# Four tiles at a time, not two, where POOL ends the layer norm of the first three units

## The chip, the cores and the metric

The kernel runs on one Trainium2 chip, on 8 cores that each compute two of the 16 graphs and do not talk to each other. The metric is the device time of the slowest core in microseconds; lower is better. Five engines work side by side, each through its own queue in program order, and wait for one another at semaphores: PE (matmuls), DVE (elementwise and reductions), ACT (activations), POOL (elementwise) and SP (issues the transfers).

## The reference, cut to what matters

```python
# x [16, 1024, 512], adj [16, 1024, 1024] (0 or 1), 8 heads of 64 columns
def layer0(x, A):                                   # W_proj, W_att, b_att
    xh = (x @ W_proj) split into 8 heads
    scores = leaky_relu(a_src[i] + a_dst[j] + b_att, 0.2), -1e30 where A == 0
    return relu(softmax(scores) @ xh)
def layer1(x, A):                                   # W, a1, a2: the same without bias and relu
    ...
def _layernorm(x, axis=-1, eps=1e-5):
    m = jnp.mean(x, axis=axis, keepdims=True)
    v = jnp.var(x, axis=axis, keepdims=True)
    return (x - m) / jnp.sqrt(v + eps)
x = _layernorm(x + layer0(x, adj))
x = _layernorm(x + layer1(x, adj))
```

## The kernel before

A core works through four **units**: layer 0 of its two graphs (units 0 and 1), then layer 1 of both (units 2 and 3). A unit has 8 heads, a head has 8 **slots**, one per tile of 128 rows, so a unit has 64 slots; slot s is step `it` = s % 8 of head s // 8. Which work is done in which slot stands in tables of numbers (`NORM`, `APPLY`, `TURN`, `PROJECT` and others); each engine walks through units, heads and slots in the same way and issues what the tables name.

The softmax is not formed directly. For a pair of nodes the sign of the sum of their scores says which branch of the leaky relu holds, so that each head needs two 0/1 masks: ACT takes the sign of the scores into `neg` (eight instructions of 128x1024 per head, `sign_tile`), DVE ands it with the adjacency (`neg`, L702) and forms the other mask by an exclusive or (`pos`, L709), in four pieces of two tiles, at steps 1, 3, 4 and 6. PE multiplies both masks with the head's values `y_parts` (L939). These values come from POOL (`y`, L382, two instructions per head), are rounded to 16 bits by ACT (L465, two per head), and what the rounding lost is put beside them by POOL for the one mask (`low_part_v`, L388) and by DVE for the other (L715). DVE reads PE's sums (`sums`, `total`, `den`, `inv`, `o`) and adds the head's result to `xs`. All of this is done for the head that comes next while PE works at the present one: in head h ACT, DVE and POOL prepare head h + 1.

A unit's layer norm is done while the next unit runs. After the last head of unit u - 1, in unit u, DVE takes the statistics of tile after tile of `xs` in the slots of `NORM` (`norm_stats`, L788, and `norm_aggregate`, L792, into `mv`); POOL makes scale and shift of them (`rstd_pair`, four short instructions: variance plus eps, minus the mean, the power -1/2, their product, L395 to L400); ACT applies scale and shift to a tile (`apply_tile`, L537) in the slots of `APPLY`, two tiles each at slots 11, 15, 22 and 30. In units 1 and 2 the normed tiles are then transposed by PE (`turn_x`, L947, from slot 13 on, every fourth slot), copied to `xT` by ACT (L474) and projected for the next layer by PE (L975, three slots behind the transposition). The last unit's norm has nothing to hide behind: it is done in pairs at the end, by the same function of POOL.

In ACT's queue the order within a slot matters: step 3 of a head issues two signs, 3 and 4, and then, in slot 11, the first two applications; signs 5, 6 and 7 come behind them. In POOL's queue of head 1 the order is: the two `y` of head 2, the first `rstd_pair`, `low_part_v`, the second `rstd_pair`; heads 2 and 3 have one `rstd_pair` behind `low_part_v`. In heads 1 of units 2 and 3 two sums of `h_sum` (L415) follow. All of POOL's and ACT's waits are on counts of a semaphore, so a wait that isn't met holds up everything behind it on that engine.

Of the kernel before, what the change touches and what calls it, by code (L numbers as in the profile page):

```python
# [22 lines left out]
fp32 = mybir.dt.float32  # L23
# [4 lines left out]
ALU = mybir.AluOpType  # L28
# [7 lines left out]
P = 128  # L36
T = N // P
# [5 lines left out]
UNITS = 2 * B  # L43
# [12 lines left out]
PAIR = 2  # L56
PAIRS = T // PAIR
# [3 lines left out]
SCORES = slice(HALF, HALF + 2 * H)  # L61
HIGH = slice(HALF + 2 * H, D + 2 * H)
ACCS = 4
ADJ_BUFS = 4
V_SIGNS = 3
G_A, G_B, G_TOP, G_ZT, G_ARGS = 1, 3, 4, 5, 6
# [3 lines left out]
def gat_two_layers(nc, x, xT_in, adjT, W0, W0T, A0, b0, W1, W1T, A1, ident_in, select_in, out):  # L70
    ctx = ExitStack()
    with ctx:
        def sb(name, shape, dt):
            return ctx.enter_context(nc.sbuf_tensor(name, shape, dt))
# [14 lines left out]
        att_blocks = [sb(f"att_blocks{l}", [P, F, 2 * H], fp32) for l in range(2)]  # L89
        column_sq = sb("column_sq", [P, F], fp32)  # L90
        score_b = sb("score_b", [P, 2, H], fp32)
        half_neg = sb("half_neg", [P, PAIR], fp32)

        xs = [sb(f"xs{g}", [P, T, D], fp32) for g in range(B)]
        mask = [sb(f"mask{g}", [P, T, N], fp8) for g in range(B)]
        adj_rows = sb("adj_rows", [P, ADJ_BUFS, N], int32)

# [35 lines left out]
        rstd = sb("rstd", [P, T], fp32)  # L133
# [3 lines left out]
        s_ps = pb("s_ps", [P, N], fp32)  # L137
        acc = [pb(f"acc{k}", [P, 512], fp32) for k in range(ACCS)]
        misc = pb("misc", [P, 512], fp32)
# [41 lines left out]
        x_in = [sem(f"x_in{g}") for g in range(B)]  # L181
        adj_in = [sem(f"adj_in{k}") for k in range(ADJ_BUFS)]
        out_stored = sem("out_stored")
# [43 lines left out]
        normed = sem("normed")  # L227
# [7 lines left out]
        rstds = sem("rstds")  # L235
# [31 lines left out]
        SUM_AT = [[s + 3 for s in HIGH_AT[0]], [36 + 3 * t for t in range(T)], *([s + 3 for s in HIGH_AT[n]] for n in (2, 3))]  # L267
        MASK = [6 + 5 * t for t in range(T)]
        X_SQUARE, X_SUM = [12, 20, 28, 36], [15, 23, 31, 39]
        NORM = [8, 9, 10, 11, 17, 18, 25, 26]  # L270
        APPLY = [11, 15, 22, 30]
        MEAN = 33
        FILL = [36, 37, 38, 39, 41, 43, 57, 58]
# [66 lines left out]
        @block.gpsimd  # L340
        def _(pool):
            def bound_h(u):

                q, l = graph(u), layer(u)
                step = 4 * u
                pool.wait_ge(guard, G_ARGS * u + G_TOP)
                if l == 0:
                    nc.gpsimd.tensor_tensor(bound_sq[:, :], d_top[:, H:H + 1], x_top[:, :], ALU.mult).then_inc(bounds, 1)
                else:
                    nc.gpsimd.tensor_scalar(bound_sq[:, :], d_top[:, H:H + 1], float(D), None, ALU.mult)\  # L350
                      .then_inc(bounds, 1)
                pool.wait_ge(bounds, step + 1)
                nc.gpsimd.tensor_scalar(bound_sq[:, :], bound_sq[:, :], SLACK / TOP ** 2, LEAST, ALU.mult, ALU.max)\
                  .then_inc(bounds, 1)
                pool.wait_ge(bounds, step + 2)
                nc.gpsimd.tensor_tensor(scale[q][:, :], bound_sq[:, :], half_neg[:, 0:1], ALU.pow).then_inc(bounds, 1)
                pool.wait_ge(bounds, step + 3)
                nc.gpsimd.tensor_scalar(bound[q][:, :], bound_sq[:, :], scale[q][:, 0:1], TOP, ALU.mult, ALU.mult)\
                  .then_inc(bounds, 1)

            def denominator_column(u):

                q = graph(u)
                pool.wait_ge(bounds, 4 * u + 4)
                nc.gpsimd.tensor_copy(h_ones[q][:, :, :, K].rearrange("p t h -> p (t h)"),
                                      bound[q][:, 0:1].to_broadcast([P, T * H])).then_inc(bounds_col, 1)

            bounds_col = sem("bounds_col")
            def scale_head(G):

                u, h = divmod(G, H)
                q = graph(u)
                if h == 0:
                    pool.wait_ge(factors, u + 1)
                    pool.wait_ge(low_copied, T * (u + 1))
                    pool.wait_ge(bounds_col, u + 1)
                if h == HEADS_HALF:
                    pool.wait_ge(high_copied, T * (u + 1))
                for k, split in ((0, lo_v), (1, lo_q)):
                    wait(pool, split, G)  # L380
                    factor = uvpq[q][:, 2 + k, :, h:h + 1].to_broadcast([P, T, KD])
                    nc.gpsimd.tensor_tensor(y[:, k], h_ones[q][:, :, h, :], factor, ALU.mult).then_inc(scaled, 1)  # L382

            def low_part_v(G):

                pool.wait_ge(rounded, 2 * G + 1)
                yp = y_parts[G % 2]
                nc.gpsimd.tensor_tensor(yp[:, 0, :, 1, :], y[:, 0], yp[:, 0, :, 0, :], ALU.subtract).then_inc(lo_v, 1)  # L388

            def rstd_pair(u, k):  # L390

                n = PAIRS * u + k
                tiles = slice(k * PAIR, (k + 1) * PAIR)
                pool.wait_ge(normed, 2 * PAIR * (n + 1))
                nc.gpsimd.tensor_scalar(rstd[:, tiles], mv[:, tiles, 1], EPS, None, ALU.add).then_inc(rstds, 1)  # L395
                nc.gpsimd.tensor_scalar(shift[:, tiles], mv[:, tiles, 0], -1.0, None, ALU.mult).then_inc(rstds, 1)
                pool.wait_ge(rstds, 4 * n + 1)
                nc.gpsimd.tensor_tensor(rstd[:, tiles], rstd[:, tiles], half_neg[:, :], ALU.pow).then_inc(rstds, 1)
                pool.wait_ge(rstds, 4 * n + 3)
                nc.gpsimd.tensor_tensor(shift[:, tiles], shift[:, tiles], rstd[:, tiles], ALU.mult).then_inc(rstds, 1)  # L400

            def sum_tile(u, t):

                q = graph(u)
                if t == 0:
                    return
                pool.wait_ge(low_copied, T * u + t + 1)
                pool.wait_ge(high_copied, T * u + t + 1)
                if t == 1:
                    wait(pool, mean_ps, u)  # L410
                else:
                    pool.wait_ge(summed, (T - 1) * u + t - 1)
                total = h_sum[:, :].rearrange("p (h o) -> p h o", h=H)
                first = h_ones[q][:, 0, :, 0:K] if t == 1 else total
                nc.gpsimd.tensor_tensor(total, first, h_ones[q][:, t, :, 0:K], ALU.add).then_inc(summed, 1)  # L415

            nc.gpsimd.memset(half_neg[:, :], -0.5).then_inc(setup_pool, 1)
            pool.wait_ge(setup_pool, 1)
            bound_h(0)
            denominator_column(0)  # L420
            scale_head(0)
            low_part_v(0)

            for u in range(UNITS):
                prep, ends = u + 1 < UNITS, u > 0
                for h in range(H):
                    G = H * u + h
                    ahead = h < H - 1 or prep
                    if ahead:
                        if h == H - 1:  # L430
                            denominator_column(u + 1)
                        scale_head(G + 1)
                    if ends and h == 1:
                        rstd_pair(u - 1, 0)
                    if ahead:
                        low_part_v(G + 1)
                    if ends and 1 <= h < PAIRS:
                        rstd_pair(u - 1, h)
                    for it in range(T):
                        if unit_job(SUM_AT, u, T * h + it) is not None:  # L440
                            sum_tile(*unit_job(SUM_AT, u, T * h + it))
                    if prep and h == H - 2:
                        bound_h(u + 1)

            for k in range(PAIRS):
                rstd_pair(UNITS - 1, k)

        @block.scalar
        def _(act):
# [81 lines left out]

            def apply_tile(u, t):

                if t % PAIR == 0:
                    act.wait_ge(rstds, 4 * (PAIRS * u + t // PAIR + 1))
                x_t = xs[graph(u)][:, t, :]
                nc.scalar.activation(x_t, x_t, ACT.Identity, bias=shift[:, t:t + 1], scale=rstd[:, t:t + 1])\  # L537
                  .then_inc(applied, 1)
# [25 lines left out]
            for u in range(UNITS):  # L564
                prep, ends = u + 1 < UNITS, u > 0
# [33 lines left out]
        def _(dve):  # L599
# [117 lines left out]
            def read_acc(G, it):  # L717

                n, a, b = acc_group(G, it)
                if it != b - 1:  # L720
# [4 lines left out]
                nc.vector.tensor_tensor(sums[:, a:b],  # L725
                                        acc[n % ACCS][:, 0:(b - a) * W2].rearrange("p (t k c) -> p t k c", k=2, c=KD),
                                        factor.to_broadcast([P, b - a, 2, KD]), ALU.mult).then_inc(acc_read, 1)
# [169 lines left out]
        def _(pe):  # L897
# [26 lines left out]
            def attend(G, it):  # L924

                bank, first, _ = acc_group(G, it)
                if it == first:
                    wait(pe, acc_read, bank - ACCS + 1)
                if it == 0:
# [3 lines left out]
                for k, edge in enumerate((pos[G % 2], neg[G % 2])):  # L933
                    for t in range(T):
# [3 lines left out]
                        for part in range(PARTS):  # L938
                            last = nc.tensor.matmul(acc[bank % ACCS][:, at:at + KD], edge[:, t, cols],  # L939
                                                    y_parts[G % 2][:, k, t, part],  # L940
# [204 lines left out]
```

## Time and profile before

| | us |
|---|---|
| time, median of 3 runs | 563.43 (562.12 to 564.48) |
| profiled execution, its own time | 560.46 |
| its span, slowest core | 558.6 |
| spans of the eight cores | 556.7 to 558.6 |
| PE busy | 461.3 (83% of the span) |
| DVE busy | 452.2 (81%) |
| ACT busy | 366.5 (66%) |
| POOL busy | 212.9 (38%) |

The profile is of one execution, on its slowest core; span is from the first to the last instruction. Busy shares are means over stages with different limits. The chain that ended last, followed back from the end, lies on DVE for 44% of the span, on PE for 40%, on ACT for 7% and on POOL for 2%. PE's first product of head 1, slot 8, begins at 214.05 us in unit 1, at 333.16 in unit 2 and at 452.52 in unit 3; the stretches that the prediction speaks of lie behind these times.

### The profile page before, as it was taken

To read this page: it belongs to the slowest core of one execution; us is meant where nothing else is said; L and a number is where in the kernel's file an instruction comes from. 1 tells how busy PE (TensorE), PEld (TensorE's weight loads), DVE (VectorE), ACT (ScalarE), POOL (GpSimd) and SP (SyncE) were. 2 spreads that over 40 slices of the span, in tenths; PEclk is the share of its full clock that TensorE was granted. 3 is DMA by queue.
4 is the path that set the end of the run, shared out by engine and by line. 5 is a ranking of instruction groups with operands and counts; after the bars stand their busy time and mean duration, and the time that the engine had idled before them with its cause. 6 is when DMAs were issued, how large, how long until landed. Compare 5 with 4: busy or idle time off the path is not lost.

```text
span 558.6 us, 19892 instructions; the slowest of 8 cores (556.7 to 558.6 us)
## 1 busy us (share of the span) xinstructions
PE 461.3 (83%) x8982; PEld 418.4 (75%) x8982; DVE 452.2 (81%) x764; ACT 366.5 (66%) x496; POOL 212.9 (38%) x213
## 2 busy tenths in 40 slices
PE   1973699999987957899979897999979896788680
PEld 1851598997877947798879796998979796777680
DVE  0019778775997779998997999998988999999995
ACT  0255365875763596899783859798767579777604
POOL 0005255323245342445212747543216536452203
PEclk9995699999997869899998989999989898888795
DMA  7606971112022000000000000000000002110003
GB/s 219 223 1 187 299 270 40 43 37 76 2 90 65 4 1 4 1 4 2 2 3 2 3 2 2 2 4 2 3 2 4 2 2 77 40 40 2 3 4 150
DMA packets 11012, 26.84 MB, mean 48 GB/s; under 512 B 1200, under 2 KB 3376, under 8 KB 10672
## 3 DMA queue, kind: packets, MB, share of 16 engines
q1 hardware_dynamic: 9824, 23.92, 13.2%
q10 hardware_dynamic: 1104, 1.64, 1.0%
q8 instruction: 71, 1.16, 0.9%
q14 instruction: 13, 0.11, 0.1%
HBM read 21.37 MB, written 4.19 MB: 46 GB/s over the span
## 4 chain that ended last, share of the span: by engine, by line
DVE 44%; PE 40%; ACT 7%; issue 4%; DMA 2%; POOL 2%; ACTq 0%; POOLq 0%; DVEq 0%
PE acc L939 19%; DVE neg L702 10%; DVE pos L709 8%; PE wide L975 7%; DVE xs L781 5%; PE misc L962 4%; ACT neg L457 4%; DVE sums L725 4%; DVE total L735 3%; PE wide L962 3%; DVE o L750 3%; DMA neg<-in_W0T 2%; DVE y_parts L715 2%; PE acc L975 1%; DVE xs L764 1%
## 5 line engine op out<-in xcount | busy, mean ns | idle before, releaser
L457 ACT ACTIVATE neg<-s_ps,sd 128x1024 fp8e4<-128x1024 f32 x253 | 267.3, 1122 | 52.0 <-PE s_ps L912 52.0
L939 PE MATMUL acc<-y_parts,pos 128*128 128x65 f16 x4096 | 185.0, 198 | 33.4 <-DVE pos L709 24.5
L939 PEld LDWEIGHTS acc<-y_parts,pos 128*128 128x128 fp8e4 x4096 | 164.1, 101 | 53.0 <-DVE pos L709 26.6
L939 PE MATMUL acc<-y_parts,neg 128*128 128x65 f16 x4096 | 182.8, 198 | 0.0
L939 PEld LDWEIGHTS acc<-y_parts,neg 128*128 128x128 fp8e4 x4096 | 157.8, 101 | 0.0
L382 POOL TENSOR_TENSOR y<-h_ones,uvpq 128x520 f32<-128x520 f32 x64 | 90.8, 1427 | 102.2 <-DVE y_parts L715 81.1
L709 DVE TENSOR_TENSOR pos<-neg,mask 128x512 int32<-128x512 int32 x128 | 112.9, 882 | 2.9
L702 DVE SCALAR_TENSOR_TENSOR neg<-neg,mask 128x512 int32<-128x512 int32 x128 | 100.6, 786 | 17.1 <-ACT neg L457 16.7
L725 DVE TENSOR_TENSOR sums<-acc,uvpq 128x390 f32<-128x390 f32 (+1 forms) x97 | 49.0, 505 | 34.8 <-PE acc L939 34.6
L388 POOL TENSOR_TENSOR y_parts<-y,y_parts 128x520 f16<-128x520 f32 x32 | 40.9, 1279 | 79.5 <-ACT y_parts L465 79.5
L537 ACT ACTIVATE xs<-xs,shift,rstd 128x512 f32<-128x512 f32 x32 | 24.3, 811 | 31.6 <-POOL shift L400 31.6
L975 PE MATMUL wide<-weight,xT 128*128 128x272 f32 x160 | 44.0, 421 | 0.4 <-ACT weight L501 0.4
L465 ACT ACTIVATE y_parts<-y 128x520 f16<-128x520 f32 x64 | 41.6, 651 | 3.6 <-POOL y L382 3.5
L415 POOL TENSOR_TENSOR h_sum<-h_sum,h_ones 128x512 f32<-128x512 f32 x24 | 34.6, 1442 | 12.4 <-ACT h_ones L489 11.0
L962 PE MATMUL wide<-weight,xT 128*128 128x256 f32 x128 | 36.1, 431 | 0.0
L975 PEld LDWEIGHTS wide<-weight,xT 128*128 128x128 f32 x160 | 30.6, 202 | 5.9 <-issue 0.5
L395 POOL TENSOR_SCALAR rstd<-mv 128x2 f32<-128x2 f32 x16 | 7.8, 488 | 69.7 <-DVE mv L792 44.8
L912 PE MATMUL s_ps<-sT,select 128*128 128x512 bf16 x64 | 20.8, 408 | 16.1 <-ACT neg L457 8.9
L781 DVE SCALAR_TENSOR_TENSOR xs<-h_mean,empty,xs 128x512 f32<-128x512 f32 x32 | 33.1, 1036 | 0.1
L735 DVE TENSOR_TENSOR total<-sums 128x520 f32<-128x520 f32 (+1 forms) x35 | 29.5, 844 | 0.9
L962 PEld LDWEIGHTS wide<-weight,xT 128*128 128x128 f32 x128 | 26.8, 219 | 4.0
L603 DVE TENSOR_REDUCE x_tops<-s_ps 128x1 f32<-128x256 f32 x4 | 1.7, 425 | 33.7 <-PE s_ps L999 33.7
(113 smaller groups left out, 432.3 us busy)
## 6 DMA issues: line engine op xcount, KB each, us to landing
adj_rows<-in_adjT SPq DMA_DIRECT2D x16, 512.0 KB, 8.2
xs<-in_x SPq DMA_DIRECT2D x8, 512.0 KB, 8.2
out_x<-xs SPq DMA_DIRECT2D x8, 512.0 KB, 2.7
xT<-in_xT SPq DMA_DIRECT2D x4, 512.0 KB, 12.2
xs<-in_xT SPq DMA_DIRECT2D x4, 512.0 KB, 14.5
weight<-in_W SPq DMA_DIRECT2D x3, 512.0 KB, 17.9
neg<-in_W0T ACTq DMA_DIRECT2D x1, 1024.0 KB, 10.9
adj_rows<-in_W1T SPq DMA_DIRECT2D x1, 1024.0 KB, 6.6
```

The lines of the kernel that those rows point to most:

```text
L382: nc.gpsimd.tensor_tensor(y[:, k], h_ones[q][:, :, h, :], factor, ALU.mult).then_inc(scaled, 1)
L388: nc.gpsimd.tensor_tensor(yp[:, 0, :, 1, :], y[:, 0], yp[:, 0, :, 0, :], ALU.subtract).then_inc(lo_v, 1)
L457: nc.scalar.activation(neg[G % 2][:, t, :], s_ps[:, :], ACT.Sign, bias=sd[graph(u)][:, t, H + h:H + h + 1], saturate=False).then_inc(signe ...
L465: nc.scalar.activation(y_parts[G % 2][:, k, :, 0, :], y[:, k], ACT.Copy).then_inc(rounded, 1)
L702: nc.vector.scalar_tensor_tensor(n32, n32, SIGN_TO_EDGE, m32, ALU.logical_shift_right, ALU.bitwise_and).then_inc(neg_made, 1)
L709: nc.vector.tensor_tensor(p32, n32, m32, ALU.bitwise_xor).then_inc(edges, 1)
L725: nc.vector.tensor_tensor(sums[:, a:b], acc[n % ACCS][:, 0:(b - a) * W2].rearrange("p (t k c) -> p t k c", k=2, c=KD), factor.to_broadcast ...
L735: nc.vector.tensor_tensor(total[:, tiles, :], s[:, tiles, 0, :], s[:, tiles, 1, :], ALU.add)\
L781: nc.vector.scalar_tensor_tensor(x_t, h_mean[q][:, :], empty[q][:, t, :], x_t, ALU.mult, ALU.add)\
L939: last = nc.tensor.matmul(acc[bank % ACCS][:, at:at + KD], edge[:, t, cols], y_parts[G % 2][:, k, t, part], start=(t == 0 and part == 0), ...
L962: last = nc.tensor.matmul(high_bank(u)[:, 0:HALF], xT_rooms[u][:, t, k, :], weight[layer(u)][:, k, HIGH], start=(k == 0), stop=(k == F - 1))
L975: last = nc.tensor.matmul(low_bank(u, t)[:, cols], xT_rooms[u][:, t, k, :], weight[layer(u)][:, k, cols], start=(k == 0), stop=(k == F - 1))
```

## The change

In the first three units POOL ends the norm for four tiles at a time. `rstd_pair(u, k)` becomes `rstd_tiles(u, tiles, n)`, which takes any range of tiles; in heads 1 and 2 (`NORM_HEADS`) it is issued once each, behind `low_part_v`, for tiles 0 to 3 and 4 to 7. Before there were four calls, one of them ahead of `low_part_v` in head 1. The statistics of tiles 6 and 7 move from slots 25 and 26 (head 3) to slots 19 and 20 (head 2). ACT waits once per four tiles, ahead of tiles 0 and 4; the slots in which it applies stay as they are. The last unit is done in pairs as before.

```diff
-        NORM = [8, 9, 10, 11, 17, 18, 25, 26]
+        NORM = [8, 9, 10, 11, 17, 18, 19, 20]
...
-            def rstd_pair(u, k):
-
-                n = PAIRS * u + k
-                tiles = slice(k * PAIR, (k + 1) * PAIR)
-                pool.wait_ge(normed, 2 * PAIR * (n + 1))
+            def rstd_tiles(u, tiles, n):
+
+                pool.wait_ge(normed, 2 * (T * u + tiles.stop))
...
-                    if ends and h == 1:
-                        rstd_pair(u - 1, 0)
                     if ahead:
                         low_part_v(G + 1)
-                    if ends and 1 <= h < PAIRS:
-                        rstd_pair(u - 1, h)
+                    if ends and h in NORM_HEADS:
+                        k = NORM_HEADS.index(h)
+                        rstd_tiles(u - 1, slice(k * QUAD, (k + 1) * QUAD), 2 * (u - 1) + k)
...
-                if t % PAIR == 0:
-                    act.wait_ge(rstds, 4 * (PAIRS * u + t // PAIR + 1))
+                if u < UNITS - 1 and t % QUAD == 0:
+                    act.wait_ge(rstds, 4 * (2 * u + t // QUAD + 1))
```

POOL's queue in head 1 of unit 1, before (`y` are the values of head 2, `y_parts` is `low_part_v`, `mv` holds mean and variance):

```order
L382 TENSOR_TENSOR y<-h_ones,uvpq 128x520 [waits lo_q]
L395 TENSOR_SCALAR rstd<-mv 128x2 [waits normed]
L396 TENSOR_SCALAR shift<-mv 128x2
L398 TENSOR_TENSOR rstd<-rstd,half_neg 128x2 [waits rstds]
L400 TENSOR_TENSOR shift<-shift,rstd 128x2 [waits rstds]
L388 TENSOR_TENSOR y_parts<-y,y_parts 128x8x65 [waits rounded]
```

And now, the same place:

```order
L384 TENSOR_TENSOR y<-h_ones,uvpq 128x520 [waits lo_q]
L390 TENSOR_TENSOR y_parts<-y,y_parts 128x8x65 [waits rounded]
L395 TENSOR_SCALAR rstd<-mv 128x4 [waits normed]
L396 TENSOR_SCALAR shift<-mv 128x4
L398 TENSOR_TENSOR rstd<-rstd,half_neg 128x4 [waits rstds]
L400 TENSOR_TENSOR shift<-shift,rstd 128x4 [waits rstds]
```

`low_part_v` has moved ahead of the group, the group is four wide, and the second group of head 1, which stood behind `low_part_v`, is gone.

DVE's queue in head 2 of unit 1, from the second piece of the masks on, before:

```order
L702 SCALAR_TENSOR_TENSOR neg<-neg,mask 128x512 [waits signed]
L709 TENSOR_TENSOR pos<-neg,mask 128x512 [waits neg_made]
L702 SCALAR_TENSOR_TENSOR neg<-neg,mask 128x512 [waits signed]
L715 TENSOR_TENSOR y_parts<-y,y_parts 128x8x65 [waits rounded]
L709 TENSOR_TENSOR pos<-neg,mask 128x512 [waits neg_made]
```

And now:

```order
L703 SCALAR_TENSOR_TENSOR neg<-neg,mask 128x512 [waits signed]
L789 BN_STATS stats<-xs 128x6
L793 BN_AGGR mv<-stats 128x2 [waits normed]
L710 TENSOR_TENSOR pos<-neg,mask 128x512 [waits neg_made]
L703 SCALAR_TENSOR_TENSOR neg<-neg,mask 128x512 [waits signed]
L716 TENSOR_TENSOR y_parts<-y,y_parts 128x8x65 [waits rounded]
L789 BN_STATS stats<-xs 128x6
L793 BN_AGGR mv<-stats 128x2 [waits normed]
L710 TENSOR_TENSOR pos<-neg,mask 128x512 [waits neg_made]
```

The two statistics that stood in head 3 stand here, each between a `neg` and its `pos`. ACT's queue keeps its order and loses two of its four waits per unit.

## Rows read from the trace of the kernel before

**Rows 1.** Chain that ended last, in order of time: start, length (us), what.
```profile
223.18 0.05 ACT xs L537
...
225.73 0.69 DVE neg L702
...
230.77 0.82 PE acc L939 x20
...
457.27 0.58 POOL rstd L395
...
552.48 0.22 POOL rstd L395
...
553.98 0.81 ACT xs L537
```

**Rows 2.** Timeline, ACT: start, length, engine, line, operation, [idle before <-releaser].
```profile
216.26 0.65 ACT L465 ACTIVATE y_parts<-y 128x520 f16<-128x520 f32 x1
...
223.18 1.52 ACT L537 ACTIVATE xs<-xs,shift,rstd 128x512 f32<-128x512 f32 x2 [2.74 <-POOL shift L400]
...
241.40 1.52 ACT L537 ACTIVATE xs<-xs,shift,rstd 128x512 f32<-128x512 f32 x2
242.80 0.60 ACT L474 ACTIVATE xT<-misc 128x512 f32<-128x512 f32 x1
...
478.93 1.52 ACT L537 ACTIVATE xs<-xs,shift,rstd 128x512 f32<-128x512 f32 x2 [4.18 <-POOL shift L400]
```

**Rows 3.** Timeline, POOL, head 1 of unit 1.
```profile
220.87 0.58 POOL L395 TENSOR_SCALAR rstd<-mv 128x2 f32<-128x2 f32 x1 [6.51 <-DVE mv L792]
...
223.11 1.13 POOL L388 TENSOR_TENSOR y_parts<-y,y_parts 128x520 f16<-128x520 f32 x1
```

**Rows 4.** Timeline, DVE, head 1 of unit 1, then heads 1 to 3 of unit 3.
```profile
217.40 0.70 DVE L735 TENSOR_TENSOR total<-sums 128x520 f32<-128x520 f32 x1
...
220.60 0.18 DVE L792 BATCH_NORM_AGGREGATE mv<-stats 128x2 f32<-128x6 f32 x1
...
223.01 0.69 DVE L788 BATCH_NORM_STATS2 stats<-xs 128x6 f32<-128x512 f32 x1
223.73 0.18 DVE L792 BATCH_NORM_AGGREGATE mv<-stats 128x2 f32<-128x6 f32 x1
...
225.73 0.69 DVE L702 SCALAR_TENSOR_TENSOR neg<-neg,mask 128x512 int32<-128x512 int32 x1 [0.95 <-ACT neg L457]
...
226.95 1.56 DVE L709 TENSOR_TENSOR pos<-neg,mask 128x512 int32<-128x512 int32 x1
...
463.35 1.66 DVE L709 TENSOR_TENSOR pos<-neg,mask 128x512 int32<-128x512 int32 x1
...
468.00 1.56 DVE L750 SCALAR_TENSOR_TENSOR o<-total,bound,inv 128x512 f32<-128x512 f32 x1
...
485.23 0.64 DVE L702 SCALAR_TENSOR_TENSOR neg<-neg,mask 128x512 int32<-128x512 int32 x1
```

**Rows 5.** Timeline, POOL and DVE, head 2 of unit 1.
```profile
232.22 1.14 POOL L388 TENSOR_TENSOR y_parts<-y,y_parts 128x520 f16<-128x520 f32 x1 [2.78 <-ACT y_parts L465]
...
232.47 1.44 DVE L735 TENSOR_TENSOR total<-sums 128x520 f32<-128x520 f32 x1
```

**Rows 6.** Timeline, POOL: the power -1/2, one and two elements per partition.
```profile
419.83 0.57 POOL L356 TENSOR_TENSOR scale<-bound_sq,half_neg 128x1 f32<-128x1 f32 x1
...
552.96 0.71 POOL L398 TENSOR_TENSOR rstd<-rstd,half_neg 128x2 f32<-128x2 f32 x1
```

**Rows 7.** Timeline, DVE and PE, head 2 of unit 1.
```profile
237.29 0.17 DVE L792 BATCH_NORM_AGGREGATE mv<-stats 128x2 f32<-128x6 f32 x1
...
240.29 1.56 DVE L709 TENSOR_TENSOR pos<-neg,mask 128x512 int32<-128x512 int32 x1
...
244.88 2.08 PE L975 MATMUL wide<-weight,xT 128*128 128x272 f32 x8
```

**Rows 8.** Timeline, PE, a projection in unit 2.
```profile
349.88 2.94 PE L975 MATMUL wide<-weight,xT 128*128 128x272 f32 x8
```

## What was predicted

> **What bounds the kernel now.** No engine is the bound by its busy time alone, so I read first the chain of work that ended last, in order of time, and look for the places where it changes engine. In head 1 of unit 1 it leaves DVE behind the second statistic, runs through POOL's four short instructions for tiles 0 and 1 and through ACT, which applies them, and by ACT's next sign back to DVE's `neg` at 225.73; at 230.77 it goes on to PE [rows 1]. In unit 3 it passes POOL in the same way at 457.27 [rows 1], and in unit 2 as well. So three times in the run the end of the kernel hangs on the moment at which ACT gets the scale and shift of its first pair.
>
> Then I read each engine's timeline at that place. ACT stands still there for 2.74 us in unit 1 [rows 2], and for less in units 2 and 3, where it arrives later; of the later pairs only those of unit 3 wait, 4.18 us at the third [rows 2]. Ahead of its first group POOL sat idle for 6.51 us, waiting for DVE [rows 3]. What limits this place is thus not POOL's time but its latency, behind DVE's statistics and ahead of ACT. The change takes 24 short instructions from POOL, and since POOL waits for DVE on both sides of them, I cost that at nothing. In the view of waits PE waits for DVE's `pos` and for DVE's half of `y_parts`, never for POOL's half, so an earlier POOL half gains nothing either.
>
> **The change part by part.** Each term is per unit, for units 1, 2 and 3.
>
> (a) The first group needs four statistics in place of two. The aggregate of tile 1 ends at 220.60 + 0.18 = 220.78, that of tile 3 at 223.73 + 0.18 = 223.91 [rows 4]: POOL starts 3.13 us later. Units 2 and 3 show the same spacing. ACT's three further signs for the next head, 5, 6 and 7, are queued behind the two applications of the first pair, and DVE's third `neg` waits for sign 5. It already waited 0.95 us for it [rows 4], so there is no slack to absorb a delay. In unit 1 PE's transposition of tile 0 waits as well. Term: +3.1, +3.1, +3.1.
>
> (b) POOL's `y_parts` subtraction moves ahead of the statistics. It ran at 223.11 [rows 3]; now it runs as soon as ACT has rounded, at 216.26 + 0.65 = 216.91 [rows 2]. There it lies beside DVE's `total` at 217.40, which takes 0.70 us alone [rows 4]. One head later the trace has exactly this pair: POOL's instruction ends at 232.22 + 1.14 = 233.36, and `total`, issued at 232.47, takes 1.44 us and ends 0.55 us behind it [rows 5]. So in unit 1 `total` would end at 216.93 + 1.14 + 0.55 = 218.62, not 218.10, and everything up to the aggregate follows: +0.5. In units 2 and 3 ACT rounds later against DVE, so that a later instruction than `total` takes the hit, and nearly all of it: +0.7. Bounds: 0, if DVE gets in first, and 0.74, the whole stretch of that row. The Trainium skill, "SBUF — State Buffer", section "Who interferes with whom", says that DVE instructions with two SBUF inputs and GpSimd's reads exclude each other for a whole instruction, and that the order of issue decides who waits. The row agrees with the first half; by the second half the hit could fall on POOL instead, and the sum below would be 1.9 us smaller.
>
> (c) The group itself. Before it took 2.31 us from POOL's start to ACT's (220.87 to 223.18, [rows 1, 3]), stretched by DVE running beside it. In the last unit, with DVE idle, it takes 1.50 us (552.48 to 553.98, [rows 1]). Behind the fourth statistic DVE has one `pos` left and then idles, so I take the first instruction at its 0.58 [rows 3], 0.36 over its 0.22 when quiet, and the rest at the quiet pace: 1.50 + 0.36 = 1.86. The power takes 0.57 us for one element per partition and 0.71 for two [rows 6]; if that goes on at 0.14 an element, four cost 0.28 more. 2.14 in place of 2.31: -0.2, between -0.8 (all quiet, no slope) and +0.3.
>
> (d) What comes back. POOL's large instructions, when they fall beside DVE's, stretch those; the ones behind the group now partly fall into DVE's longer wait. In unit 1 the first `y` of the next head runs while DVE waits, so that `pos` at 226.95 shrinks from 1.56 to about 0.70, which `total` takes for the same number of elements [rows 4]: -0.9. The second `y` still follows DVE's `y_parts` and stretches what it did. In units 2 and 3 two sums of `h_sum` stand between group and `y`, so POOL's large work begins at about the old time while DVE resumes some 3 us later, in the middle of it; on the path to PE nearly nothing is won in unit 2: -0.1. In unit 3 the path stays on DVE, and `o` comes free of POOL (1.56 at 468.00 [rows 4]): -0.9. At the far end all stretching behind the group vanishes. DVE has two such instructions there in unit 1, three up to PE in unit 2 and five in unit 3; at 0.96 each, the most that one loses (1.66 at 463.35 [rows 4], less 0.70), that is 1.9, 2.9 and 4.8. The near end is 0.
>
> First group: 3.1 + 0.5 - 0.2 - 0.9 = 2.5; 3.1 + 0.7 - 0.2 - 0.1 = 3.5; 3.1 + 0.7 - 0.2 - 0.9 = 2.7. Together +8.7.
>
> (e) The second group waits for tiles 6 and 7, now in slots 19 and 20. In unit 1 the aggregate of tile 5 ends at 237.29 + 0.17 = 237.46, and the `pos` behind slot 20's statistic begins at 240.29 [rows 7]. In between stand `neg`, `pos`, `neg` and `y_parts`, and now also two statistics of 0.69 + 0.18 each [rows 4], less some 0.3 us in which DVE waited: 240.29 + 1.74 - 0.3 = 241.7. With the 2.1 of (c), POOL ends at about 243.8 to 243.9. ACT reaches the third pair at 241.40 [rows 2] and now stands there 2.5 us. Behind it in ACT's queue is the copy of `xT` that PE's projection at 244.88 [rows 7] needs; it ended at 242.80 + 0.60 [rows 2], so 1.5 us of that are covered and 1.0 is not, or a little more if the power grows. From 230.77 on [rows 1] the chain of unit 1 is PE up to the end of head 3, so this goes to the end. Taken +1.2 in units 1 and 2. DVE's 1.74 us of statistics that move from head 3 to head 2 are covered there, since the third `pos` of head 2 (1.56 at 240.29 [rows 7]) is no longer stretched by POOL's `y`, which comes after the group. In unit 3 DVE is the path in both heads, so the move itself sums to nothing, but ACT starts the third pair about as much later as POOL, some 3.7 us behind 478.93 [rows 2]. Two applications and two signs, 3.6 us, come before DVE's `neg` at 485.23 [rows 4], which leaves 2.7 of cover; the rest, 0.9 or so, is taken. Term: +1.2, +1.2, +0.9, bounds 0 and 2.5 each.
>
> (f) PE's rate. Behind a stall in unit 2 PE's matmuls run slower for a while: the projection at 349.88 takes 2.94 us [rows 8], that of rows 7 in unit 1 2.08. In unit 1 PE now stands still for over 5 us at the transposition, but it has two tiles of work between that and slot 16 in which to come back. Taken 0, bound +0.9.
>
> Sum: 8.7 + 3.3 = **+12.0 us**. The profiled execution took 560.46 us (span 558.6 and 1.9 around it) and becomes 572.5. It is 3 us under the median of 563.43, which thus becomes **575.4**. The bounds added up, with (b), (e) at 0 and (c), (d) at their far ends: 3 x (3.1 - 0.8) - 9.6 = -2.7; at the other end 3 x (3.1 + 0.74 + 0.3) + 7.5 + 0.9 = +20.8.
>
> **Rivals.** 1: the second group is covered. ACT has small waits for PE in heads 2 and 3 of units 1 and 2 that can take up its lag, and in unit 3 the third pair's wait may stay hidden; with a little more of (d), +6 to +7: 570. For it: ACT waited 4.18 us there [rows 2] without the chain passing it. Against: PE's projection has only 1.5 us of cover. 2: ACT's lag becomes the bound in heads 2 to 4, and PE runs slower behind a stall in each unit: (e) at 2.5, (f) in units 1 and 3: 8.7 + 7.5 + 1.8 = +18: 581. Against it: ACT waits for PE once a head, so lag is worked off. 3: the waits are paid back, every stretched DVE instruction behind the group falls free and the group runs quiet; the lower bound above, -2.7: 561. Against it: (a) alone is 9.4. 4: faster. If ACT's later start were taken up by waits that DVE has anyway, (a) to (c) would cost nothing and (d) would stay in full, -9.6: 554. It decides at DVE's wait for sign 5, which must grow by less than DVE gets back. Against it stands the chain itself, which runs through the first pair in all three units [rows 1], and that DVE's wait is only 0.95 us long now [rows 4].
>
> **How the numbers follow.** Forecast 0.62 (+8 to +16 us); rival 1 0.17; rival 2 0.12; rival 3 0.05; rival 4 0.04. The time is the forecast's, 575.4. The range reaches from 569.0 to 581.0: the forecast, most of rival 1 and half of rival 2, about 0.82. A measurement of this kernel tells about 0.5% from no change, here 2.8 us: slower 0.91, same 0.05, faster 0.04.
>
> **What would show it.** In the profile after: ACT's wait at the first pair grows by about 3 us in each of the three units (to some 6, 4 and 4 us) and DVE's wait for sign 5 to about 4; a new wait of ACT of 2 to 3 us at the third pair in units 1 and 2; `total` or `neg` beside POOL's `y_parts` in head 1 at about 1.3 us; PE's transposition waiting over 5 us in unit 1. The prediction is wrong if the chain no longer passes POOL in head 1, or if DVE's wait for ACT there stays near 1 us.

## The result and the profile after

The changed kernel takes 573.13 us (median of 4 runs, 571.73 to 573.20); the kernel before, run beside it on the same chip, 563.20 us (562.12 to 564.48). The ratio is 1.0169, with a 95% interval of 1.0143 to 1.0196: 8 to 11 us slower, where 12.0 were forecast. The profiled execution took 573.2 us, with a span of 571.2 on its slowest core. Some executions of these kernels are slower as a whole, at a lower granted clock; every ratio here is of the other executions alone, against those of the kernel before on the same chip.

The page after, busy time of each engine and the shares of the chain that ended last:

```profile
PE 459.6 (80%) x8951; PEld 420.5 (74%) x8982; DVE 448.6 (79%) x764; ACT 365.8 (64%) x496; POOL 194.9 (34%) x189
...
DVE 45%; PE 36%; ACT 8%; issue 5%; DMA 3%; POOL 2%; ACTq 0%; POOLq 0%; DVEq 0%
```

POOL executes 24 instructions fewer, and the span is longer: its busy time was never the limit. The view of waits after says where the time went (engine, line, waited for: us in total, times, longest us):

```profile
ACT xs L538 <- POOL shift L400: 49.3, 10, 17.2
DVE neg L703 <- ACT neg L456: 27.8, 28, 4.3
...
PE misc L948 <- ACT xs L538: 10.6, 2, 6.1
```

In the kernel before the same three were 31.6, 16.7 and 2.5 us. ACT waits longer for the scale and shift, DVE for ACT's signs, PE's transposition for the applied tile. The chain that ended last after, head 1 of unit 1 (start, us, what), against [rows 1]:

```profile
226.30 0.19 DVE mv L793
...
226.57 0.58 POOL rstd L395
...
227.46 1.02 POOL rstd L398
...
229.50 0.80 ACT xs L538
230.30 1.01 ACT neg L456
...
231.33 0.69 DVE neg L703
...
235.50 0.82 PE acc L940 x20
```

It is the chain of before, starting at the fourth aggregate instead of the second. The timeline of DVE after (start, us, engine, line, operation, [idle before <-releaser]), unit 1, then unit 2, against [rows 4]:

```profile
219.40 1.27 DVE L736 TENSOR_TENSOR total<-sums 128x520 f32<-128x520 f32 x1
...
223.17 0.18 DVE L793 BATCH_NORM_AGGREGATE mv<-stats 128x2 f32<-128x6 f32 x1
...
226.30 0.18 DVE L793 BATCH_NORM_AGGREGATE mv<-stats 128x2 f32<-128x6 f32 x1
...
231.33 0.69 DVE L703 SCALAR_TENSOR_TENSOR neg<-neg,mask 128x512 int32<-128x512 int32 x1 [4.28 <-ACT neg L456]
...
232.55 0.68 DVE L710 TENSOR_TENSOR pos<-neg,mask 128x512 int32<-128x512 int32 x1
...
342.14 0.99 DVE L739 TENSOR_SCALAR den<-total 128x8 f32<-128x8 f32 x1
...
353.58 1.47 DVE L703 SCALAR_TENSOR_TENSOR neg<-neg,mask 128x512 int32<-128x512 int32 x1 [4.27 <-ACT neg L456]
...
358.39 0.74 DVE L751 SCALAR_TENSOR_TENSOR o<-total,bound,inv 128x512 f32<-128x512 f32 x1
```

POOL after, the same two places, against [rows 3]:

```profile
218.98 1.14 POOL L390 TENSOR_TENSOR y_parts<-y,y_parts 128x520 f16<-128x520 f32 x1 [2.62 <-ACT y_parts L464]
226.57 0.58 POOL L395 TENSOR_SCALAR rstd<-mv 128x4 f32<-128x4 f32 x1 [6.45 <-DVE mv L793]
...
227.42 1.05 POOL L398 TENSOR_TENSOR rstd<-rstd,half_neg 128x4 f32<-128x4 f32 x1
...
350.95 1.18 POOL L415 TENSOR_TENSOR h_sum<-h_sum,h_ones 128x512 f32<-128x512 f32 x1
352.30 1.18 POOL L415 TENSOR_TENSOR h_sum<-h_sum,h_ones 128x512 f32<-128x512 f32 x1 [0.17 <-POOL h_sum L415]
353.44 1.06 POOL L384 TENSOR_TENSOR y<-h_ones,uvpq 128x520 f32<-128x520 f32 x1
```

DVE's wait for sign 5 is 4.28 us, before 0.95. Behind it POOL has a lead: in unit 2 two sums and a `y` run from 350.95 to 354.50, for the most part while DVE stands still until 353.58. ACT after, against [rows 2]:

```profile
228.78 1.52 ACT L538 ACTIVATE xs<-xs,shift,rstd 128x512 f32<-128x512 f32 x2 [6.36 <-POOL shift L400]
...
248.83 1.52 ACT L538 ACTIVATE xs<-xs,shift,rstd 128x512 f32<-128x512 f32 x2 [2.59 <-POOL shift L400]
...
351.03 1.52 ACT L538 ACTIVATE xs<-xs,shift,rstd 128x512 f32<-128x512 f32 x2 [5.25 <-POOL shift L400]
...
494.39 1.52 ACT L538 ACTIVATE xs<-xs,shift,rstd 128x512 f32<-128x512 f32 x2 [5.41 <-POOL shift L400]
```

The wait at 248.83 is the new one, for the second group of four. PE after, its transposition and the projection behind that wait, against [rows 7]:

```profile
229.74 1.08 PE L948 MATMUL misc<-ident,xs 128*128 128x128 f32 x4 [6.08 <-ACT xs L538]
...
250.93 1.38 PE L976 MATMUL wide<-weight,xT 128*128 128x272 f32 x5 [1.16 <-issue]
```

To compare kernels without the scatter between cores, the experiments use one mark, the start of DVE's `o`, which comes once a head: the us from the one at the end of head 0 to the one at the end of head 4 of a unit (heads 1 to 4), median of the eight cores of the profiled execution.

| kernel | unit 1 | unit 2 | unit 3 |
|---|---|---|---|
| before | 56.75 | 59.08 | 56.47 |
| after | 60.93 | 61.78 | 58.53 |
| after minus before | +4.18 | +2.70 | +2.06 |
| first group of four alone | 59.59 | 60.53 | 58.16 |
| second group of four alone | 58.56 | 61.66 | 57.43 |
| statistics moved alone | 57.59 | 60.49 | 57.39 |
| after, applications behind signs 5 to 7 | 60.94 | 61.67 | 56.60 |
| after, those and transpositions late | 58.52 | 59.65 | 56.71 |
| after, group ahead of `y_parts` | 60.32 | 63.08 | 59.27 |
| after, applications behind sign 5 | 60.41 | 61.43 | 57.97 |
| after, POOL held | 61.59 | 63.75 | 60.77 |
| before, applications behind sign 5 | 55.93 | 56.98 | 54.99 |

The three differences of after add up to 8.9 us of the 8 to 11. Where a kernel is compared by the ratio, its us are that share of the kernel before.

### The profile page after: what moved, and what is told of

Read it like the earlier page. It is cut to its first block, busy times and chain, and to the rows that moved or that the text cites. A ratio compares the mean times of both kernels' runs of the same rounds, so it can differ in the third digit from the quotient of the medians.

```text
span 571.2 us, 19837 instructions; the slowest of 8 cores (562.4 to 571.2 us)
## 1 busy us (share of the span) xinstructions
PE 459.6 (80%) x8951; PEld 420.5 (74%) x8982; DVE 448.6 (79%) x764; ACT 365.8 (64%) x496; POOL 194.9 (34%) x189
## 3 DMA queue, kind: packets, MB, share of 16 engines
q8 instruction: 71, 1.16, 0.9%
## 4 chain that ended last, share of the span: by engine, by line
DVE 45%; PE 36%; ACT 8%; issue 5%; DMA 3%; POOL 2%; ACTq 0%; POOLq 0%; DVEq 0%
PE acc L940 17%; DVE neg L703 10%; DVE pos L710 7%; PE wide L976 7%; ACT neg L456 5%; DVE xs L782 5%; PE misc L963 4%; DVE sums L726 4%; DVE total L736 3%; DMA weight<-in_W 3%; DVE o L751 3%; DVE y_parts L716 2%; PE wide L963 2%; DVE stats L789 2%; DVE den L739 1%
## 5 line engine op out<-in xcount | busy, mean ns | idle before, releaser
L940 PEld LDWEIGHTS acc<-y_parts,pos 128*128 128x128 fp8e4 x4096 | 166.0, 101 | 45.5 <-DVE pos L710 19.6
L384 POOL TENSOR_TENSOR y<-h_ones,uvpq 128x520 f32<-128x520 f32 x64 | 89.6, 1405 | 124.2 <-DVE y_parts L716 99.3
L710 DVE TENSOR_TENSOR pos<-neg,mask 128x512 int32<-128x512 int32 x128 | 105.7, 826 | 2.9
L390 POOL TENSOR_TENSOR y_parts<-y,y_parts 128x520 f16<-128x520 f32 x32 | 39.6, 1238 | 94.2 <-ACT y_parts L464 94.2
L976 PE MATMUL wide<-weight,xT 128*128 128x272 f32 x160 | 42.7, 411 | 3.3 <-issue 2.3
L976 PEld LDWEIGHTS wide<-weight,xT 128*128 128x128 f32 x160 | 29.8, 196 | 8.8 <-issue 3.6
L913 PE MATMUL s_ps<-sT,select 128*128 128x512 bf16 x33 | 13.6, 419 | 25.5 <-ACT neg L456 9.8
L736 DVE TENSOR_TENSOR total<-sums 128x520 f32<-128x520 f32 (+1 forms) x35 | 30.9, 884 | 0.9
L963 PEld LDWEIGHTS wide<-weight,xT 128*128 128x128 f32 x128 | 25.5, 208 | 3.5
L395 POOL TENSOR_SCALAR rstd<-mv 128x4 f32<-128x4 f32 (+1 forms) x10 | 4.4, 439 | 66.4 <-DVE mv L793 41.8
```

The source lines that it names most:

```text
L710: nc.vector.tensor_tensor(p32, n32, m32, ALU.bitwise_xor).then_inc(edges, 1)
L736: nc.vector.tensor_tensor(total[:, tiles, :], s[:, tiles, 0, :], s[:, tiles, 1, :], ALU.add)\
L963: last = nc.tensor.matmul(high_bank(u)[:, 0:HALF], xT_rooms[u][:, t, k, :], weight[layer(u)][:, k, HIGH], start=(k == 0), stop=(k == F - 1))
L976: last = nc.tensor.matmul(low_bank(u, t)[:, cols], xT_rooms[u][:, t, k, :], weight[layer(u)][:, k, cols], start=(k == 0), stop=(k == F - 1))
```

## The experiments

**The change in parts.** Theory: the first group of four carries most of the cost, the second the rest, the place of the statistics nothing. Rival: the moved statistics, which lengthen head 2 on DVE.

The first group alone (tiles 4 to 7 in pairs as before, their statistics in slots 25 and 26 again):

```
-NORM_HEADS = (1, 2)
+NORM_GROUPS = {1: slice(0, 4), 2: slice(4, 6), 3: slice(6, 8)}
...
-        NORM = [8, 9, 10, 11, 17, 18, 19, 20]
+        NORM = [8, 9, 10, 11, 17, 18, 25, 26]
...
+                    if ends and h in NORM_GROUPS:
+                        rstd_tiles(u - 1, NORM_GROUPS[h], 3 * (u - 1) + h - 1)
```

> Only the first group is of four (tiles 0 to 3, behind low_part_v); tiles 4, 5 and 6, 7 are ended in pairs and their statistics stand in slots 17, 18, 25, 26 as before. Theory (ACT's first pair waits for four statistics and holds up the signs behind it): head 1 of each unit gets longer by 2.7 to 2.9 us, of which units 2 and 3 win back 1 to 1.4 in head 2, so about +6 us against the kernel before. Rival (the second group, or the statistics moved into head 2, carry the loss): at most +2.

Measured: ratio 1.0089 (1.0068 to 1.0111), +5.0 us. The units cost 2.8, 1.5 and 1.7 us more, 6.0 together, against the 2.5, 3.5 and 2.7 of the prediction: units 2 and 3 come out cheaper.

The second group alone (pairs in head 1 as before, tiles 4 to 7 in head 2, statistics in slots 19 and 20), and the statistics moved alone in the kernel before:

```
+                    if ends and h == 1:
+                        rstd_tiles(u - 1, slice(0, 2), 3 * (u - 1))
                     if ahead:
                         low_part_v(G + 1)
...
+                    if ends and h == 1:
+                        rstd_tiles(u - 1, slice(2, 4), 3 * (u - 1) + 1)
+                    if ends and h == 2:
+                        rstd_tiles(u - 1, slice(4, 8), 3 * (u - 1) + 2)
```
```
-        NORM = [8, 9, 10, 11, 17, 18, 25, 26]
+        NORM = [8, 9, 10, 11, 17, 18, 19, 20]
```

> Only the second group is of four (tiles 4 to 7, statistics in slots 17 to 20); tiles 0 to 3 are ended in two pairs as before. Theory: ACT waits some 2.5 us at the third pair in units 1 and 2, of which PE's projection feels 1.0 to 1.4 each, and unit 3 next to nothing: +2 to +3.5 us against the kernel before. Rival (the second group carries the loss): +7 or more.

> The kernel before with the last two statistics in slots 19 and 20 and nothing else changed; POOL still works in pairs, the last in head 3. Theory: DVE's work is only moved from head 3 to head 2, where it has room in units 1 and 2: within 1 us of the kernel before, ACT's wait at the third pair not longer than now. Rival (the masks of head 3 come late because two statistics stand between neg and pos): +3 us or more, with PE waiting for pos at the start of head 3.

Measured: 1.0055 (1.0038 to 1.0072), +3.1 us, and 1.0022 (1.0006 to 1.0037), +1.2 us. By the table the move alone lengthens the units by 0.8, 1.4 and 0.9 us, part of which comes back elsewhere, and the wait for four tiles adds 1.0, 1.2 and 0. The move was not free, as step (e) took it to be. The two parts are not independent: by the ratios they make 8.1 us of the 9.5, by the table 11.3 against 8.9.

**What hangs on the first pair.** In the changed kernel, the first two applications put behind signs 5 to 7:

```
-        APPLY = [11, 15, 22, 30]
+        APPLY = [14, 15, 22, 30]
```

> The changed kernel with the first pair applied in slot 14 in place of 11, that is behind signs 5, 6 and 7 in ACT's queue; POOL and DVE are as in the changed kernel. Theory (the signs behind the waiting application carry the cost): DVE's wait for sign 5 in head 1 falls from 4.3 us to under 1, only PE's transposition still waits in unit 1; 5 to 8 us faster than the changed kernel, +2 to +5 against the kernel before. Rival (POOL's earlier low_part_v stretching DVE, or the wider group itself): still +8 or more.

Measured: 1.0122 (1.0102 to 1.0143), +6.9 us: less was won than expected. PE and DVE in unit 1 of this kernel:

```profile
229.68 1.09 PE L948 MATMUL misc<-ident,xs 128*128 128x128 f32 x4 [7.33 <-ACT xs L538]
...
225.66 0.68 DVE L703 SCALAR_TENSOR_TENSOR neg<-neg,mask 128x512 int32<-128x512 int32 x1
...
233.77 0.43 DVE L726 TENSOR_TENSOR sums<-acc,uvpq 128x260 f32<-128x260 f32 x1 [1.30 <-PE acc L940]
```

DVE's `neg` no longer waits, but PE's transposition waits 7.33 us and DVE then waits for PE. Units 1 and 2 stay where they were: in unit 1 head 1 shortens from 17.9 to 14.0 us, and head 2 grows from 13.3 to 16.9. Unit 3, which has no transposition, is back at 56.60. So two paths lead from the first application. (The transposition was not released by itself.) Both released, with the transpositions of tiles 0 and 1 later too:

```
-        TURN = [13 + 4 * t for t in range(T)]
+        TURN = [16, 18, *(13 + 4 * t for t in range(2, T))]
-        APPLY = [11, 15, 22, 30]
+        APPLY = [14, 15, 22, 30]
```

> The changed kernel, with both things that hang on the first application released: the first applications go behind signs 5 to 7 (slot 14), and PE's transpositions of tiles 0 and 1 go from slots 13 and 17 to 16 and 18 (their projections from 16 and 20 to 19 and 21). Theory: the first group costs time by these two paths alone, and behind signs 5 to 7 alone nothing was won in units 1 and 2 because the transposition still waited. Then units 1 and 2 (60.93 and 61.78 us from head 1 to head 4 in the changed kernel, 56.75 and 59.08 before) lose most of their excess, to within 1.5 us of before each, unit 3 is at 56.5 as with the signs alone, and the run is 1 to 4 us over the kernel before: a ratio of 1.002 to 1.007. Rival: ACT's applications and copies come too late for PE's projections in any slot, or DVE's added statistics themselves cost it: units 1 and 2 stay over 60 us and the ratio over 1.010.

Measured: 1.0035 (1.0017 to 1.0052), 563.17 us: four fifths of the loss against the unedited kernel before is gone. Units 2 and 3 came out as expected, 0.6 and 0.2 us over before, unit 1 a little above with 1.8. What the change costs once both paths are free needs the kernel with pairs and the same two edits beside it:

> The kernel before (pairs), with the same two releases: first applications behind signs 5 to 7, transpositions of tiles 0 and 1 in slots 16 and 18. Theory: already before the change the first pair was on the path in all three units (head 1 takes 15.1 to 16.1 us where its neighbours take 13.3); with both ways free head 1 shortens by 1 to 1.5 us a unit and the later heads give back part of it to ACT's lag: -1 to -4 us, a ratio of 0.993 to 0.998. Rival: head 1 is bound by DVE's two more statistics and not by the wait, or the lag is paid in full one head later: within 0.5 us of before.

Measured: 0.9973 (0.9958 to 0.9988), 560.39 us, 1.5 us faster by the ratio: units 2 and 3 won 1.1 and 0.5 us and unit 1 lost 2.0, as its head 3 now takes 16.4 us where before it took 13.3. With both paths free in both kernels, the ratios differ by 0.0062, so the change still costs 3.5 us of its 9.5. The wait at the first pair, by these two paths, is thus the cause of some 6 us. The 3.5 that stay are near the 3.1 of the second group alone, which these edits leave as it is; that they are the same was not shown.

**Sign 5 alone ahead.** Slot 12 in place of 11, first in the kernel before, then in the changed one:

```
-        APPLY = [11, 15, 22, 30]
+        APPLY = [12, 15, 22, 30]
```

> The kernel before, with the first two applications in slot 12, so that ACT makes sign 5 for the next head ahead of them. Theory: DVE's wait for sign 5 (0.95 us in the profile of before) hangs on the applications and goes; in unit 3 all of it is won (-0.5 to -1), in units 1 and 2 at most what PE's transposition in slot 13 leaves: together -0.5 to -2 us, a ratio of 0.996 to 0.999. Rival: the two paths end within some 0.2 us of each other in units 1 and 2 and the wait only moves to sign 6 or to the transposition, in unit 3 to PE: within 0.3 us of before.

> The changed kernel with the first two applications in slot 12, behind sign 5 (what took 4 us off the kernel before). Theory of two paths: DVE's third neg no longer waits, its fourth still waits for signs 6 and 7 behind the applications, and PE's transposition in slot 13 waits in units 1 and 2 as before. Then units 1 and 2 gain little, at most 1 us each on the changed kernel's 60.93 and 61.78, and unit 3, which has no transposition, 1 to 2: a ratio of 1.011 to 1.014. Rival: the third neg was all that held head 1, and sign 5 ahead is worth as much as with pairs: -4 us, 1.010 or less.

Measured: the kernel before becomes 557.41 us, 0.9912 (0.9883 to 0.9940), 4.9 us faster by the ratio and faster than both kernels: more than expected. In unit 2 DVE gets from `total` to the resumed `neg` in 7.31 us, 8.34 in the kernel before, and its next `pos` takes 0.68 us, 1.66 before; the expectation counted the wait alone. DVE in unit 2 of that kernel:

```profile
343.63 0.68 DVE L702 SCALAR_TENSOR_TENSOR neg<-neg,mask 128x512 int32<-128x512 int32 x1
...
346.16 1.29 DVE L702 SCALAR_TENSOR_TENSOR neg<-neg,mask 128x512 int32<-128x512 int32 x1 [0.16 <-ACT neg L457]
```

The third `neg` has lost its wait and the fourth gets one of 0.16 us only. With the group of four the same edit gives 1.0121 (1.0106 to 1.0136), as expected, though unit 3 won only 0.6 us: there the fourth `neg` still waits 3.7 us in each unit, and in units 1 and 2 the transposition too, 6.86 and 4.38 us.

**Steps (b) and (d).** The group ahead of `y_parts` again, in the changed kernel:

```
+                    if ends and h == 1:
+                        rstd_tiles(u - 1, slice(0, QUAD), 2 * (u - 1))
                     if ahead:
                         low_part_v(G + 1)
```

> The changed kernel, with POOL's group for tiles 0 to 3 put ahead of its y_parts in head 1 again (one step of the change undone: the order). Theory, step (b): POOL's y_parts beside DVE's total and den costs 0.57 us in unit 1 and 0.83 in units 2 and 3, all of it ahead of the first group. Then total goes back from 1.27 to 0.70 us and den from 0.99 to 0.17, POOL's group starts 0.5 to 0.8 us earlier, and the run is 1 to 2.2 us shorter than the changed kernel: a ratio of 1.013 to 1.015 to the kernel before in place of 1.017. Rival: y_parts, now run behind the group and followed by the sums of h_sum and by y, pushes these into DVE's work, which loses there what it won: 1.017, no gain.

Measured: 1.0177 (1.0143 to 1.0211), no gain, as the rival has it. `total` in unit 1 is back at 0.70 us and unit 1 is 0.6 us shorter, but units 2 and 3 are 1.3 and 0.7 longer. The chain in unit 2 of this kernel:

```profile
351.95 1.54 DVE neg L704
353.50 1.49 DVE y_parts L717
...
358.67 3.44 PE wide L977 x8
```

POOL has lost the lead that `y_parts` ahead of the group gave it, DVE's `y_parts` takes 1.49 us, and PE's projection behind the stall takes 3.44 us in place of 1.91. The reverse test: in the changed kernel POOL is held behind its first group until ACT's sign 5.

```
                         rstd_tiles(u - 1, slice(k * QUAD, (k + 1) * QUAD), 2 * (u - 1) + k)
+                        if h == 1:
+                            pool.wait_ge(signed, signs_by_act(G + 1, 6))
```

> The changed kernel, in which POOL, behind the first group of four in head 1, waits for ACT's sign 5 before it goes on with the sums of h_sum and y. DVE waits for the same sign, so POOL's large instructions start together with DVE's work and no longer run in DVE's wait (in unit 2 of the changed kernel the two sums and the first y ran from 350.95 to 354.50, and DVE resumed at 353.58). Theory: step (d) of the prediction was mis-sized in units 2 and 3, since POOL's lead in that wait takes the stretch off DVE's pos, o and xs behind it. Without the lead o is back at 1.5 us in unit 2, unit 2 grows from 61.78 to 63.2 us or more, unit 3 from 58.53 to 59.5 or more, unit 1 by 0.5 to 0.9: +2.5 to +4.5 us on the changed kernel, a ratio of 1.021 to 1.025 to the kernel before. Rival: the time won in units 2 and 3 comes from elsewhere (ACT and PE working off what waited), and POOL's place does not matter: 1.017.

Measured: 1.0253 (1.0231 to 1.0276), which is 4.7 us above the changed kernel by the two ratios; the units grow by 0.7, 2.0 and 2.2 us. DVE and PE in unit 2:

```profile
355.97 1.67 DVE L712 TENSOR_TENSOR pos<-neg,mask 128x512 int32<-128x512 int32 x1
...
360.52 1.62 DVE L753 SCALAR_TENSOR_TENSOR o<-total,bound,inv 128x512 f32<-128x512 f32 x1
...
360.65 0.40 PE L942 MATMUL acc<-y_parts,pos 128*128 128x65 f16 x4 [2.65 <-DVE pos L712]
360.86 1.07 PE L942 MATMUL acc<-y_parts,neg 128*128 128x65 f16 x16
361.74 3.19 PE L978 MATMUL wide<-weight,xT 128*128 128x272 f32 x8
```

`pos` and `o` are stretched again, here and on core 3, and from the resumed `neg` to PE's `acc` takes 6.89 us (353.76 to 360.65) where the changed kernel took 4.95. POOL's lead in DVE's wait is what gave time back in units 2 and 3. The projection is stretched here, but on five of the eight cores, core 3 among them, it kept its 2.08 us behind the same wait of 2.65 us.

## Why the prediction was right, and where a size was off

Marks in the profiled executions give each step its own number, in us for units 1, 2 and 3.

| step | predicted | measured | how |
|---|---|---|---|
| (a) four statistics | 3.1, 3.1, 3.1 | 3.13 each | aggregates at 223.17 and 226.30 |
| (b) `y_parts` ahead | 0.5, 0.7, 0.7 | 0.57, 0.82, 0.82 | `total` 1.27 - 0.70; `den` 0.99 - 0.17 |
| (c) the group | -0.2 each | -0.1 each | 226.57 to 228.78 is 2.21, before 2.31 |
| (d) given back on the path | -0.9, -0.1, -0.9 | -0.9, -1.1, -2.2 | see below |
| (f) PE's rate | 0 | 0, -1.3, 0 | see below |
| (e) second group | 1.2, 1.2, 0.9 | 1.2, 1.1, 0.5 | waits of PE; the rest of unit 3 |
| sum | 3.7, 4.7, 3.6 | 3.9, 2.6, 2.1 | table of heads: 4.2, 2.7, 2.1 (unit 3 by construction) |

**(a) to (c)** held. From `total` to the resumed `neg` took 8.33 us before and 11.93 after in unit 1 (219.40 to 231.33), 12.18 in unit 2: +3.6 and +3.8. The power of four elements took 1.05 us, 0.17 an element and not 0.14. The order of issue was as taken: POOL's `y_parts` at 218.98 came first, and `total` at 219.40 paid. In unit 2 the hit fell on `den`, as the step said a later instruction: 0.99 us for 8 elements per partition. This agrees with the Trainium skill, "SBUF — State Buffer", section "Who interferes with whom", which counts a `tensor_scalar` in a two-port mode among those that can contend with GpSimd.

**(d), units 2 and 3, is the step that was mis-sized.** The prediction put it: "on the path to PE nearly nothing is won in unit 2: -0.1", since POOL's work would begin at about the old time and DVE resume "in the middle of it". The two sums and the first `y`, which took 1.4 to 1.6 us beside DVE before, took 1.06 to 1.18; the sums were over when DVE resumed, and the `y` had just begun. The resumed `neg` was stretched (1.47), but the two `pos` and `o` took 0.68, 0.69 and 0.74 us, before 1.66, 1.45 and 1.55. The truth lies between the value taken and the far end of that step's range. From `neg` to PE's `acc` takes 4.95 us in unit 2 (353.58 to 358.53), where before it took 6.00. In unit 3 DVE takes 8.18 us from the resumed `neg` to the first `neg` of the next head (476.52 to 484.70) where it took 10.40.

**(f) had the wrong sign in unit 2.** Before, PE stood still for 2.77 us ahead of that `acc`, and its matmuls behind were slow; after, it waited 0.84 us. PE before, then after:

```profile
348.78 0.40 PE L939 MATMUL acc<-y_parts,pos 128*128 128x65 f16 x4 [2.77 <-DVE pos L709]
```
```profile
358.53 0.30 PE L940 MATMUL acc<-y_parts,pos 128*128 128x65 f16 x4 [0.84 <-DVE pos L710]
```

The chain in unit 2 before:

```profile
348.78 1.28 PE acc L939 x20
350.06 2.75 PE wide L975 x8
```

and after:

```profile
358.53 0.82 PE acc L940 x20
359.35 1.91 PE wide L976 x8
```

That is 4.03 us against 2.73, or -1.3. The windows over the projection (from:to and length in us, busy us of PE, PEld, DVE, ACT and POOL, granted clock, DMA share, GB/s), before and after:

```profile
349.80:352.80 3.00, 3.00 (x18) 2.36 (x16) 2.93 (x4) 0.00 (x0) 1.40 (x1) 0.70 0.00 0
```
```profile
359.20:361.20 2.00, 2.00 (x17) 1.59 (x14) 1.97 (x3) 0.79 (x2) 1.13 (x1) 1.00 0.00 0
```

A granted clock of 0.70 of 2.4 GHz is part of the stretch at the lower level of 1.2 GHz; after, all of it is at the upper. So it is on all cores: by the timeline this projection takes 2.93 to 3.65 us on the eight before, and 2.08 on each after. That the shorter wait is the reason is not shown: with POOL held, PE waited 2.65 us on every core, and on five of them the projection ran at the upper level. What decides the clock there stays open.

PE was at the lower level for a while after as well, behind its wait of 6.08 us in unit 1 (four groups of 16 matmuls at 1.03 to 1.08 us in place of 0.68), but came back ahead of the projection, as (f) argued there, on six of the eight cores; on cores 0 and 1 that projection took 2.50 us at a granted clock of 0.81.

**(e)** held in size where it said: ACT waited 2.59 us in unit 1 at the third pair, PE 1.16 and 1.12 us ahead of the projection behind it. (The row names no releaser; ACT's copy ended at 250.83, and PE went on at 250.93.) In unit 3 the third pair waited 5.41 us, and the chain passes POOL's second group there too, at 492.87; by what is left of that unit it cost half of what was taken. That its moved statistics sum to nothing was wrong on its own (+1.2 us on the time), and hidden in the changed kernel: over the first group alone, the second adds 1.3, 1.3 and 0.4 us, about what its waits make. The forecast was 2.1 to 2.5 us too high (the time rose by 9.9 by the medians, 9.5 by the ratio). Of the 12.0 the steps as measured leave 8.6: (d) and (f) take off 3.6 us and (e) 0.5, and the small excesses of (a) to (c) put back 0.7. That the time came out another 1 us nearer to the forecast is luck: it lies outside the heads that the sum counts. In the profiled execution head 6, which the prediction leaves out, takes 17.9 us in units 1 and 2 on the slowest core, and 16.5 before.

The signs named in the prediction came, ACT's wait at the first pair in units 2 and 3 larger than named (5.25 us, not some 4). Rivals 1 to 4 fell: the second group was not covered, PE was not slower behind its stalls in every unit, and the chain still runs through POOL's first group in all three units. But rival 1's little more of (d) did come, and more than a little.

## To carry to other kernels

A latency between three engines costs by what is queued behind its end; list all of it, since releasing one path (the signs) gained nothing in units 1 and 2 while another (the transposition) is as late. Before work is batched, look for the one instruction that the stalled engine needs next and put it ahead of the batch: here one sign ahead of the applications made the kernel before 0.9% faster. And where a wait grows, count what other engines get done in it at their unhindered pace, and read PE's granted clock behind it on every core, since the same wait of 2.65 us left it at the upper level on five cores and not on three. And to price a change under an edit, make the edit in both kernels: against the unedited kernel four fifths of the loss seemed gone, against the edited one it is under two thirds.

## What the runs showed of the hardware

A swap of order that stretches DVE in one place can pay by the lead it gives POOL in another: `y_parts` ahead of the group costs 0.57 to 0.82 us on DVE, and undoing that won nothing. And a change elsewhere moved where PE's clock falls in head 6, which it does not touch. The windows of head 6 of unit 1, from `o` to `o`, in the profiled execution after, cores 3 and 6 (columns as above):

```profile
core 3: us, PE busy (x) PEld busy (x) DVE busy (x) ACT busy (x) POOL busy (x), PEclk, DMA share, GB/s
290.40:305.30 14.90, 11.95 (x279) 11.26 (x278) 13.14 (x34) 8.86 (x12) 5.16 (x7) 1.00 0.01 3
...
core 6: us, PE busy (x) PEld busy (x) DVE busy (x) ACT busy (x) POOL busy (x), PEclk, DMA share, GB/s
292.60:310.50 17.90, 14.96 (x280) 13.66 (x279) 13.15 (x35) 8.84 (x12) 3.97 (x7) 0.81 0.01 2
```

On core 3 the head takes 14.9 us at the full clock, on core 6 17.9 at 0.81 on average, and a projection in it 3.76 us; in the kernel before all eight cores take 16.5 to 16.6. The spans of after range from 562.4 to 571.2 us among cores that do the same work, and heads 6 of units 1 and 2 make 6.0 of these 8.8 us (cores 3 and 6); the time is that of the slowest. What decides it on a core was not tried.
